# Probabilities times context as three rounded products in a perceiver's first cross attention

## The edit

The product of probabilities and context is taken as high times high, high times low and low times high, in the rounded type. ScalarE rounds the turned probabilities, VectorE subtracts to get the low part, and GpSimd splits each context once. The maximum is taken for each bank of scores, the exponential runs and frees them bank by bank, and half of the scaling by the sum moves to ScalarE. The fills of later contexts come somewhat earlier. The small weights, the mask and the bias rows are loaded after the last product, since the split parts lie in their memory; the bias rows are then rounded by GpSimd, the pooled key weight is made in the first feed-forward stage, and a small product goes from the end of the attention to the start of the stage after that feed-forward part, where three filler matmuls are left out.

```diff
 # GpSimd
+            def ctx_parts(b):
+                if b >= 2:
+                    pool.wait_ge(sem["pv_done"], 4 * (b - 1))
+                for half_of in range(2):
+                    part = slice(4 * half_of, 4 * half_of + 4)
+                    ins = pool.tensor_copy(ctx_hi[b % 2][:, part, :], ctx(b)[:, part, :])
+                link(ins)
+                pool.wait_ge(sem["prep_psum"], 4 * (b + 1))
+                for half_of in range(2):
+                    part = slice(4 * half_of, 4 * half_of + 4)
+                    ins = pool.tensor_tensor(ctx_lo[b][:, part, :], ctx(b)[:, part, :], ctx_hi[b % 2][:, part, :].bitcast(F32),
+                                             ALU.subtract)
+                ins.then_inc(sem["ctx_split"], 1)
             ctx_norm(1)
+            ctx_parts(0)
             ctx_norm(2)
             latent_keys(2)
-            quantise_weights()
+            ctx_parts(1)
             ctx_norm(3)
             latent_keys(3)
+            ctx_parts(2)
+            quantise_weights()
+            ctx_parts(3)
 # ScalarE
-                act.activation(prob[:, k % 2, 0:S].rearrange("p (j n) -> p j n", j=2), scores[:, 0:2, :], ACT.Exp,
-                               bias=nmax[:, k:k + 1], accum_out=sums[:, k, 0:1])
-                act.activation(prob[:, k % 2, S:S0], scores[:, 2, 0:N], ACT.Exp,
-                               bias=nmax[:, k:k + 1], accum_out=sums[:, k, 1:2]).then_inc(sem["exp_done"], 1)
+                for j, part in enumerate((slice(0, 512), slice(512, S), slice(S, S0))):
+                    act.activation(prob[:, k % 2, part], scores[:, j, 0:part.stop - part.start], ACT.Exp,
+                                   bias=nmax[:, k:k + 1], accum_out=sums_a[:, k, j:j + 1]).then_inc(sem["exp_done"], 1)
+            def scale_first(k):
+                act.wait_ge(sem["rinv_ready"], k + 1)
+                act.activation(prob[:, k % 2, 0:512], prob[:, k % 2, 0:512], ACT.Copy, scale=rinv[:, k:k + 1]).then_inc(sem["p_ready"], 1)
+            def pt_rounded(k, j):
+                act.wait_ge(sem["pt_psum"], 3 * k + j + 1)
...
+                act.activation(pt_hi[:, (k // 2) % 2, 4 * j:4 * j + 4, lo:lo + P],
+                               bk(3 + (3 * k + j) % 2).rearrange("p (a n) -> p a n", a=4), ACT.Copy).then_inc(sem["pt_hi"], 1)
+                if 1 <= k <= TILES_A:
+                    pt_rounded(k - 1, 0)
+                    pt_rounded(k - 1, 1)
                 if k < TILES_A:
                     exp_a(k)
+                    scale_first(k)
 # VectorE
             def max_a(k):
+                v.wait_ge(sem["s_first"], k + 1)
+                v.tensor_reduce(most[:, 0:1], scores[:, 0, :], X, ALU.max)
                 v.wait_ge(sem["s_ready"], k + 1)
-                v.tensor_reduce(mx2[:, k, 0:1], scores[:, 0:2, :], XY, ALU.max)
+                v.tensor_reduce(most[:, 1:2], scores[:, 1, :], X, ALU.max)
 # pt_evac
-                    ins = v.tensor_copy(pt[:, (k // 2) % 2, 4 * j:4 * j + 4, lo:lo + P],
-                                        bk(3 + n % 2).rearrange("p (a n) -> p a n", a=4))
+                    v.wait_ge(sem["pt_hi"], 2 * k + j + 1)
+                    rounded = pt_hi[:, (k // 2) % 2, 4 * j:4 * j + 4, lo:lo + P].bitcast(F32)
+                    ins = v.tensor_tensor(pt_lo[(k // 2) % 2][:, 4 * j:4 * j + 4, lo:lo + P],
+                                          bk(3 + n % 2).rearrange("p (a n) -> p a n", a=4), rounded, ALU.subtract)
 # norm_a
-                v.tensor_scalar(prob[:, k % 2, :], prob[:, k % 2, :], rinv[:, k:k + 1], None, ALU.mult).then_inc(sem["p_ready"], 1)
+                v.tensor_scalar(prob[:, k % 2, 512:S0], prob[:, k % 2, 512:S0], rinv[:, k:k + 1], None, ALU.mult).then_inc(sem["p_second"], 1)
 # TensorE, scores_a and pv_a
-                if k >= 1:
-                    pe.wait_ge(sem["exp_done"], k)
+                    if k >= 1:
+                        pe.wait_ge(sem["exp_done"], 3 * (k - 1) + 1 + j)
...
+                pe.wait_ge(sem["ctx_split"], b + 1)
                 for k in range(KT):
-                    mm(bk(6 + c)[:, 0:256], ctx(b)[:, k, c * P:(c + 1) * P], pt[:, i % 2, k, :], start=k == 0, stop=k == KT - 1)
+                    hi, lo = (a[:, k, c * P:(c + 1) * P] for a in (ctx_hi[b % 2], ctx_lo[b]))
+                    mm(bk(6 + c)[:, 0:256], hi, pt_hi[:, i % 2, k, :], start=k == 0, stop=False)
+                    mm(bk(6 + c)[:, 0:256], hi, pt_lo[i % 2][:, k, :], start=False, stop=False)
+                    mm(bk(6 + c)[:, 0:256], lo, pt_hi[:, i % 2, k, :], start=False, stop=k == KT - 1)
...
-                if k == 15:
-                    vo_product()
...
-            keep_clock(bk(0), 20)
+            vo_product()
+            keep_clock(bk(0), 17)
```

More of the change, by code:

```diff
@@ L49 @@
 TWO23 = 8388608.0
-ROUNDED = 5
+ROUNDED = 2
 QMAX = 127.0
@@ L83 @@
 SMALL = ("attn", "next", "wo1", "wq", "wk", "wv", "wo")
-LOADS = ("x", "cols", "rows", "wq0", "wkt0", "wvo0", "wqkv", "tables")
+LOADS = ("x", "cols", "wq0", "wkt0", "wvo0", "wqkv", "tables")
 EVENTS = LOADS + (
@@ L135, in perceiver @@
         cols = sb("cols", [P, NCOLS])
+        at_rows = (nc.sbuf_base + 31) // 32 * 32
         rows = sb("rows", [P, len(ROWS) * C])
@@ L147, in perceiver @@
         low_rows = sb("low_rows", [P, 2])
+        fw = sb("fw", [P, KC])
+        taps = sb("taps", [P, 3])
+        at_wvo = (nc.sbuf_base + 31) // 32 * 32
         wvo = sb("wvo", [P, G, C])
@@ L160, in bias_parts @@
         def bias_parts():
-            return [slice(i, min(i + KC * C, BIAS_C)) for i in range(0, BIAS_C, KC * C)][:BIASES]
+            return [slice(i, min(i + KC * C, BIAS_C)) for i in range(0, BIAS_C, KC * C)]
         def col(name, i=0):
@@ L192, in perceiver @@
         rinv = sb("rinv", [P, TILES_D])
+        sums_a = sums[:, :, :].rearrange("p k a -> p (k a)")[:, 0:3 * TILES_A].rearrange("p (k a) -> p k a", a=3)
         rowv = sb("rowv", [P, 4, 32])
@@ L244, in perceiver @@
         cols_hi = nc.alloc_sbuf_tensor_at("sb_cols_hi", [P, 2, KC, S0], F32R, offset=at_xnt)
+        ctx_hi = [nc.alloc_sbuf_tensor_at(f"sb_ctx_hi{i}", [P, KT, C], F32R, offset=at_rows + i * 8192) for i in range(2)]
+        ctx_lo = [nc.alloc_sbuf_tensor_at(f"sb_ctx_lo{i}", [P, KT, C], F32R, offset=at)
+                  for i, at in enumerate((at_ctx, at_ctx + 4 * KT * C, at_ring + 4 * (4096 + 2048), at_w))]
+        pt_hi = nc.alloc_sbuf_tensor_at("sb_pt_hi", [P, 2, 9, C], F32R, offset=at_pt)
+        pt_lo = [nc.alloc_sbuf_tensor_at(f"sb_pt_lo{i}", [P, KT, C], F32R, offset=at)
+                 for i, at in enumerate((at_rows + 2 * 8192, at_wvo))]
         lo_place = (2, 3, 1, 3)
@@ L425, in _ @@
             sp.dma_start(wvbd[:, :], wvbd_in).then_inc(sem["tables"], 16)
[L426 to L431, removed]
             def load_expert(n, halves=(0, 1)):
@@ L454, in _ @@
             sp.dma_start(wv0, wv0_in.rearrange("(k p) n -> p k n", p=P)).then_inc(sem["wvo0"], 16)
+            sp.wait_ge(sem["pv_done"], 12)
+            sp.dma_start(rows[:, :], rows_in.partition_broadcast(P).rearrange("p a n -> p (a n)")).then_inc(sem["wqkv"], 16)
             sp.wait_ge(sem["s_ready"], TILES_A)
             sp.dma_start(wo0, wo0_in.rearrange("(h p) n -> p h n", p=P)).then_inc(sem["wvo0"], 16)
+            sp.wait_ge(sem["pv_done"], 2 * KC * B)
+            sp.dma_start(small[:, :, :, :], small_in.rearrange("m (k p) n -> p m k n", p=P)).then_inc(sem["tables"], 16)
+            for i in range(2):
+                sp.dma_start(maskb[i * N:(i + 1) * N, :].bitcast(I32), mask_in).then_inc(sem["tables"], 16)
+            sp.wait_ge(sem["consts"], 4)
+            for lo in (0, LO_ROW):
+                sp.dma_start(erows[lo:lo + E, :], erows_in).then_inc(sem["tables"], 16)
             sp.wait_ge(sem["y0_psum"], 2)
@@ L635, in _ @@
             latent_keys(1)
+            def ctx_parts(b):
[11 more added lines that the diff above has]
+                ins.then_inc(sem["ctx_split"], 1)
             pool.wait_ge(sem["ctx_first"], 2)
             ctx_norm(1)
+            ctx_parts(0)
             ctx_norm(2)
             latent_keys(2)
-            quantise_weights()
+            ctx_parts(1)
             ctx_norm(3)
             latent_keys(3)
+            ctx_parts(2)
+            quantise_weights()
+            ctx_parts(3)
             pool.wait_ge(sem["s_ready"], TILES_A)
             pool.memset(arena_q[:, 3072:4096], 0.0).then_inc(sem["zeroed"], 1)
+            pool.wait_ge(sem["pv_done"], 2 * KC * B)
+            pool.memset(bias_c[:, :].bitcast(F32), 0.0).then_inc(sem["consts"], 1)
             norm_root(1)
+            tables_loaded(pool)
+            link(pool.tensor_copy(bias_c[0:E, 0:BIAS_C], erows[0:E, 0:BIAS_C]))
+            for part in bias_parts():
+                hi = bias_hi[LO_ROW:ROWS_BOTH, 0:part.stop - part.start]
+                link(pool.tensor_copy(hi, erows[LO_ROW:ROWS_BOTH, part]))
```

(99 more changed lines are left out.)

42 lines of the change are left out of this document (17 added, 25 removed).

## The program it belongs to

```python
def xattn(x, latents, ...):                     # x: context (4, 1024, 256); latents (4, 64, 256)
    xn, ln = layernorm(x, g, b), layernorm(latents, g, b)
    q = ln @ Wq + bq
    k, v = split(concat([xn, ln], axis=1) @ Wkv + bkv)
    sim = einsum('bhid,bhjd->bhij', heads(q) * DH ** -0.5, heads(k))
    out = einsum('bhij,bhjd->bhid', softmax(sim), heads(v))
    return merge(out) @ Wo + bo
x = x + xattn(ctx_1024, layernorm(x), ...)
x = x + quantised_attention(layernorm(x), ...)
x = x + ffn(layernorm(x), ...)                  # then a second layer of three parts
```

## Baseline

| | us |
|---|---|
| median of three runs | 492.36 |
| profiled execution, its own time | 493.24 |
| span of that profile | 491.5 |
| TensorE busy (share of the span) | 434.2 (88%) |
| VectorE busy | 349.3 (71%) |
| ScalarE busy | 206.2 (42%) |
| GpSimd busy | 117.5 (24%) |
| product with the context (line 1868), busy, 256 instructions | 58.0 |

### Its profile

One profiled execution on the slowest core, in us unless ns is written; L12 is line 12 of the kernel. 1 busy time (PEld: TensorE's weight loads), 2 busy tenths in 40 slices (PEclk: granted clock), 3 DMA queues, 4 the chain that ended last, 5 costly groups with the idle time before them and its releaser, 6 DMA issues.

```text
span 491.5 us, 8553 instructions
## 1 busy us (share of the span) xinstructions
PE 434.2 (88%) x3324; PEld 331.0 (67%) x3324; DVE 349.3 (71%) x853; ACT 206.2 (42%) x407; POOL 117.5 (24%) x119
## 2 busy tenths in 40 slices
PE   6999899999999998647889777898987988999994
PEld 3887788888888886313444445566665554899994
DVE  3885999987877524888732488988885577877772
ACT  1544644435441101346020286676661241467650
POOL 5145088580000000000000088858200000000000
PEclk9999999999999999867899999999999899999997
DMA  8990200000000203994242799374937000048700
GB/s 276 353 246 3 86 1 2 0 1 0 2 1 0 87 0 116 375 375 160 82 177 87 161 235 222 69 189 84 372 112 275 1 2 0 1 144 305 238 1 23
DMA packets 40649, 59.79 MB, mean 122 GB/s; under 512 B 1408, under 2 KB 31632, under 8 KB 40608
## 3 DMA queue, kind: packets, MB, share of 16 engines
q1 hardware_dynamic: 40608, 59.23, 39.8%
HBM read 58.97 MB, written 0.26 MB: 121 GB/s over the span
## 4 chain that ended last, share of the span: by engine, by line
PE 66%; DVE 18%; issue 9%; ACT 5%; POOL 1%; DMA 1%; POOLq 0%; DVEq 0%; ACTq 0%
PE bank L1868 11%; PE scores L1831 10%; PE scores L2379 5%; PE bank L2223 3%; PE scores L2206 3%; PE bank L2397 3%; PE scores L1850 3%; DVE sb_prob L1507 2%; PE scores L2397 2%; PE bank L2206 2%; PE scores L1763 2%; PE scores L2112 2%; PE bank L1884 1%; PE bank L1870 1%; PE bank L1897 1%
## 5 line engine op out<-in xcount | busy, mean ns | idle before, releaser
L905 ACT ACTIVATE sb_prob<-sb_prob,sb_nmax 128x1024 f32<-128x1024 f32 x32 | 36.8, 1150 | 24.8 <-DVE sb_nmax L1507 24.7
L600 POOL TENSOR_TENSOR sb_rstd<-sb_var,sb_half 128x2 f32<-128x2 f32 (+1 forms) x5 | 3.9, 773 | 171.1 <-DVE sb_var L1040 119.2
L1831 PE MATMUL scores<-sb_cols_hi,sb_qs 128*128 128x512 f32 x128 | 40.2, 416 | 1.1 <-ACT sb_prob L759 1.1
L757 ACT ACTIVATE sb_prob<-scores,sb_nmax 128x1024 f32<-128x1024 f32 x16 | 17.8, 1113 | 54.3 <-DVE sb_nmax L1147 54.2
L1507 DVE CUSTOM_DVE_ANT_0 sb_prob<-scores,sb_maskb 128x1024 f32<-128x1024 f32 x32 | 38.8, 1214 | 0.1
L1723 PE MATMUL scores<-sb_identb 128*128 128x512 bf16 x119 | 31.1, 419 | 7.9 <-DVE sb_arena_o L1401 6.0
L1141 DVE TENSOR_REDUCE sb_mx<-scores 128x1 f32<-128x1024 f32 x16 | 19.6, 1224 | 15.7 <-PE scores L1836 15.7
L2206 PE MATMUL scores<-sb_ident,sb_prob 128*128 128x128 f32 x128 | 20.3, 281 | 9.9 <-ACT sb_pt L878 5.9
L1868 PE MATMUL bank<-sb_pt,sb_ctx 128*128 128x256 f32 x128 | 29.0, 379 | 0.0
L1723 PEld LDWEIGHTS scores<-sb_identb 128*128 128x128 bf16 x119 | 12.5, 107 | 23.7 <-issue 11.3
L2206 PEld LDWEIGHTS scores<-sb_ident,sb_prob 128*128 128x128 f32 x128 | 13.4, 140 | 22.3 <-ACT sb_prob L905 16.8
(11 more groups left out here) (515 smaller groups left out, 1203.2 us busy)
## 6 DMA issues: line engine op xcount, KB each, us to landing
sb_ctx<-in_ctx SPq DMA_DIRECT2D x6, 1024.0 KB, 11.2
sb_xnt<-in_ctxt SPq DMA_DIRECT2D x16, 256.0 KB, 7.3
sb_arena_q<-in_ctxt SPq DMA_DIRECT2D x16, 256.0 KB, 11.8
sb_ring<-in_w1b SPq DMA_DIRECT2D x4, 1024.0 KB, 6.6
sb_ring<-in_w2b SPq DMA_DIRECT2D x4, 1024.0 KB, 9.6
sb_wA<-in_w1b SPq DMA_DIRECT2D x4, 1024.0 KB, 4.9
sb_wA<-in_w2b SPq DMA_DIRECT2D x4, 1024.0 KB, 8.4
sb_ring<-in_w2a SPq DMA_DIRECT2D x3, 1024.0 KB, 7.6
```

Source lines behind the costliest of these rows:

```text
L905: act.activation(smd[:, k % 2, :], smd[:, k % 2, :], ACT.Exp, bias=nmax[:, k:k + 1], scale=-1.0, accum_out=sums[:, k, 0:1]).then_inc(sem[" ...
L1831: mm(bk(j), qs[k % 2][:, part, c, :], columns[:, c, j * 512:(j + 1) * 512], start=n == 0, stop=n == 3 * KC - 1)
```

## On the chip

Slower: a run takes 1.5% more time than it did.

The kernel became slower: 499.48 us (498.70 to 499.85) against 492.13 us, a ratio of 1.0147 with a 95% interval of 1.0125 to 1.0168. The profiled execution has a span of 497.2 us.

The account below looks back on a forecast made before the run. TensorE was taken to set the pace in the first cross attention. 492.4 - 9.4 (products) - 0.9 (small product moved) + 1.8 (three steps without gain) + 0.5 (last tile) = 484.4 us, range 479.5 to 490 us.

Parts of the forecast that it names:

- TensorE's saving: First cross attention: 24 rounded matmuls replace each float32 product, 2.87 for 3.46 us; 16 products lose 0.59 us each, together 9.4 us.
- the 0.9 us gained by the small product that left it: End of the first cross attention: a small product (0.87 us) moves to where filler matmuls made way, counted as 0.9 us.
- the 0.5 us lost with the last tile: Last tile of the first cross attention: longer chain from scores to scaled probabilities, half a microsecond lost.
- I take the gain of these three steps as lost, 1.8 us: Three attention steps with VectorE busy 8.94 of 9.20, 8.60 of 8.90, 8.69 of 9.20 us: no gain there, 1.8 us added.
- Later steps have slack: 6.59 of 9.80 us: Later steps of the first cross attention: VectorE busy only 6.59 of 9.80 us, so no gain was taken as lost.
- GpSimd's split of the contexts ready in time: GpSimd splits each context in under 10 us; all four should be ready before their product, the second with least margin.
- Late loads "have only the next stage's idle queues to use": Loads that start late can use only the idle queues of the next stage; no time was counted for them.
- The way to slower: Exponential behind two ScalarE roundings, VectorE waiting for both: one microsecond lost in each of 16 steps, near 499 us; slower 0.08.

## Review

### Why the prediction was wrong

It said 484.4 us (479.5 to 490) and faster; measured were 499.48, against 492.13 before.

- **TensorE's saving: right.** 24 rounded matmuls were to take 2.87 us in place of 3.46, and take 2.84. Steps with little else shortened by 0.3 to 0.6 us. The end of the stage, from the last tile's scores to the first normalised row, went from 31.7 to 29.3 us; the 0.9 us gained by the small product that left it and the 0.5 us lost with the last tile lie there and were not tried alone.
- **"I take the gain of these three steps as lost, 1.8 us": this step failed.** The prediction named VectorE's waits for ScalarE, but took a lost gain for the worst that they can cost, in three steps where VectorE was nearly full. It took a step for as long as its busiest engine, but a step can be longer than any engine is busy. With the change the three steps did not keep their length but grew by 4.65, 0.40 and 1.57 us, so the term of 1.8 us measured 8.4. The first of them, the step into the second batch, took 13.80 us (9.15 before), VectorE being busy for 11.08 and ScalarE for 7.39 of them. **The main cause of the slowdown is that the change lengthens the alternation of ScalarE and VectorE: ScalarE got two roundings, a third exponential and half of the scaling, some of the columns' roundings went behind them, and in some steps TensorE now waits at the end of that chain.** TensorE's waits in the main part of the stage went from 2.3 to 11.3 us, about as much more as the product saves; VectorE's waits for ScalarE went from 4.4 to 22.1 us. With the scaling alone given back to VectorE that step took 10.42 us, the stage 162.4 instead of 165.9 and the kernel 494.49. With the rounding and subtraction of the columns alone put ahead again the step took 11.07 us, the one before it 2.4 us more, the stage 163.7 and the kernel 496.75. With the product alone in float32 again the kernel took 496.41 us, no slower, though TensorE had its 9.4 us back; the long step still took 12.57 us, so the two roundings do not make it. The third exponential was not tried alone.
- **"Later steps have slack: 6.59 of 9.80 us": wrong in two of them.** Two steps went from 9.89 us each to 11.19 and 11.10, since the transposes of the quantised weights were moved there and wait for ScalarE's evacuation behind rounding, exponential and scaling. With these transposes alone moved two steps on, both took 9.3 us and the stage 162.8: nearly as large a part as the scaling. Slack of VectorE said nothing of ScalarE's order.
- **GpSimd's split of the contexts ready in time: right, but it was no free work.** TensorE never waited for it, but it slowed VectorE. With GpSimd's subtractions left out the stage took 163.7 us and the kernel 496.88.
- **Late loads "have only the next stage's idle queues to use": the rounding of the bias rows that came with the loads was missed.** GpSimd does it while VectorE normalises for the next stage; two instructions took 2.0 us instead of 0.7. Without that rounding and the load of what it rounds, the two stages behind the attention took 88.1 us instead of 90.6 (87.3 before) and the kernel 496.96, with the other loads as late as ever.
- **The way to slower was named, near 499 us, with a round trip of three engines, and given a chance of 0.08.** The mechanism came, but unevenly: four of fifteen steps lost over a microsecond each, and in one of them the granted clock fell beside it. That the number fits is luck: the 499 counts one microsecond in each of 16 steps against the gain (492.4 - 9.4 + 16), not beyond it as the prediction says, and 3.3 us of the measured loss lie behind the stage, where this way has none.

By the profiles, 6.6 us in the three steps, 3.7 us in the two with the transposes (2.5 us longer instead of 1.2 shorter) and 3.3 us behind the stage make 13.6 of the 15.1 us between forecast and measurement; the rest is not split up.

The single undoings add up to more than the loss (the intervals are wide, and a shorter wait in one place may uncover another); how they go together was not tried, and none alone reaches the time before.

### What to carry to other kernels

Before work is moved from the engine that sets the pace to others with spare time, follow one whole step as a chain through their queues. Here ScalarE was idle for nearly half of the longest step and still held TensorE up, by what stood in its queue ahead of the instruction that TensorE needed. Look first at the steps that carry something extra: the four that lost most had fills together with statistics, or moved transposes and evacuations. And when small work is moved to an idle engine "off the path", check which instructions of other engines run beside it, and what they take then.

### What the runs showed of the hardware

- GpSimd can hold up an instruction of VectorE to several times its length: beside GpSimd's two subtractions of 117.07 to 122.5 us one subtraction of VectorE took 2.60 us, 0.41 us in the mean before. With GpSimd's subtractions left out the mean of that group fell from 0.633 to 0.475 us.

```profile
117.64 2.60 DVE L1185 TENSOR_TENSOR sb_qs<-sb_arena_q,sb_qs 128x256 fp32r<-128x256 f32 x1
120.16 0.68 DVE L1200 TENSOR_REDUCE sb_mx<-scores 128x1 f32<-128x512 f32 x1
```

  The reduction behind it, which has one input, in PSUM, took 0.68 us as ever. The Trainium skill's "SBUF — State Buffer", section "Who interferes with whom", says that a VectorE instruction with two inputs in SBUF contends with a GpSimd instruction that reads SBUF, and that the port pair the two engines share is an exclusive lock. This trace agrees in these two instructions: the subtraction with both inputs in SBUF was held up, the reduction was not.

- A wait of TensorE of 2.96 us was followed by 6 us at a granted clock of 0.51. With the scaling back on VectorE the wait at that place was 1.61 us and the clock stayed at 1.00; but with the product in float32 the wait there was 2.95 us and the clock stayed at 1.00 too. So the length of that wait alone does not decide; what does is not shown here.

- At a granted clock of 1.00 a float32 matmul is two instructions of 216 ns for 256 columns (16 in 3.46 us), a rounded one a single instruction of 118 ns (24 in 2.84 us): three rounded products cost 0.82 of one float32 product.
